# Last batch's output norm and residual sum moved between engines in three stages of a transformer kernel

## The edit

In the three stages the residual sum (stages 1, 5 and 6), the norm of the output (5 and 6) and the norm of the sum (1) of the last batch alone are issued on VectorE. GpSimd keeps the inverse root of the variance. All other batches are computed as before.

```diff
@@ stage 1, differential_attention: GpSimd, step(b, s, live)
-                if s == 12 and -1 in live:
+                if s == 12 and -1 in live and 0 in live:
                     add_residual(ref(b, -1))
...
-                if s == 15 and -1 in live:
+                if s == 15 and -1 in live and 0 in live:
                     norm_sum(ref(b, -1))
@@ stage 1: VectorE
+            def add_last(b):
+                dve.wait_ge(res_loaded.sem, res_loaded.at(b, 16))
+                dve.wait_ge(y_normed.sem, y_normed.at(b, 1))
+                nc.vector.tensor_tensor(x_res[:, :, :], x_res[:, :, :], y[:, :, :], ALU.add).then_inc(y_ready.sem, 1)
+
+            def norm_last(b):
+                roots_sum.wait(dve, b, 0)
+                for t in range(NT):
+                    last = normalise(nc, y[:, t, :], x_res[:, t, :], mv_y, rstd_y, t)
+                last.then_inc(normed_ready.sem, 1)
...
                         if s == 12:
                             for t in range(NT):
                                 norm_output(ref(b, -1), t)
+                            if 0 not in live:
+                                add_last(ref(b, -1))
                         if s == 14:
                             for t in range(NT):
                                 sum_stats(ref(b, -1), t)
+                            if 0 not in live:
+                                norm_last(ref(b, -1))
@@ stage 5, gated_ffn: GpSimd
             following.ahead_gpsimd(pool)
             if LAST:
-                norm_output(B - 1)
+                roots.step(pool, B - 1, 0, rstd_y[:, :], mv_y[:, :, 1], EPS, neg_half[:, :])
@@ stage 5: VectorE
+            def norm_last(b):
+                roots.wait(dve, b, 0)
+                dve.wait_ge(stored.sem, stored.at(b - 1, 16))
+                for t in range(NT):
+                    last = normalise(nc, out_sb[:, t, :], yn[:, t, :], mv_y, rstd_y, t)
+                last.then_inc(normed.sem, 1)
+                dve.wait_ge(normed.sem, normed.at(b, 1))
+                dve.wait_ge(x_res_in.sem, x_res_in.at(b, 16))
+                nc.vector.tensor_tensor(out_sb[:, :, :], out_sb[:, :, :], x_res[:, :, :], ALU.add).then_inc(y_ready.sem, 1)
+
             if LAST:
                 output_stats(B - 1)
+                norm_last(B - 1)
@@ stage 6, diffusion_attention: GpSimd, drain(b)
                 following.ahead_gpsimd(pool)
-                norm_output(b - 1)
+                roots.step(pool, b - 1, 1, rstd[:, :], mv[:, :, 1], EPS, neg_half[:, :])
+                standing_wait(pool, roots.ready.sem, roots.ready.at(b - 1, 2), passed_pool.sem)
@@ stage 6: VectorE
+            def norm_last(b):
+                roots.wait(dve, b, 1)
+                for t in range(NT):
+                    last = normalise(nc, y[:, t, :], h[:, t, :], mv, rstd, t)
+                last.then_inc(y_normed.sem, 1)
+                dve.wait_ge(y_normed.sem, y_normed.at(b, 1))
+                nc.vector.tensor_tensor(x_res[:, :, :], x_res[:, :, :], y[:, :, :], ALU.add).then_inc(y_ready.sem, 1)
...
             def drain(b):
                 for s in range(STEPS):
                     step(b, s, (-1,))
...
+                norm_last(b - 1)
```

## The program it belongs to

```python
ln = lambda v: (v - v.mean(-1)) * rsqrt(v.var(-1) + 1e-5)
x1 = X + ln(diff_attention(ln(X)));  h1 = ln(x1)      # stage 1 (normed for stage 2)
...                                                   # stages 2 to 4
x2 = x1 + ln(y2 + gated_ffn(y2))                      # stage 5, second gated network
h  = ln(x2)                                           # stage 6, diffusion attention
h  = h + token_diffusion(ln1(h))
h  = h + channel_diffusion(ln2(h))
x3 = x2 + ln(h)
...                                                   # stage 7, mixture of experts
```

## Baseline

| | |
|---|---|
| median of three runs | 4143.86 us (4141.88 to 4153.07) |
| profiled execution, its time and its span | 4166.02 us, 4164.3 us |
| mean granted TensorE clock in it | 0.945 |
| PE, DVE, ACT, POOL busy (share of the span) | 89%, 57%, 43%, 40% |

### Its profile

One profiled execution on the slowest core, in us unless ns is written; L12 is line 12 of the kernel. 1 busy time (PEld: TensorE's weight loads), 2 busy tenths in 40 slices (PEclk: granted clock), 3 DMA queues, 4 the chain that ended last, 5 costly groups with the idle time before them and its releaser, 6 DMA issues. The chain is left out here.

```text
span 4164.3 us, 60620 instructions
## 1 busy us (share of the span) xinstructions
PE 3688.5 (89%) x17520; PEld 2214.7 (53%) x17520; DVE 2371.9 (57%) x6484; ACT 1794.2 (43%) x4090; POOL 1670.5 (40%) x1891
## 2 busy tenths in 40 slices
PE   6999999999869999899899989868999999658995
PEld 3556655565535555555455555534555555345664
DVE  6677777677555564233556633426666666355556
ACT  2445544445435555211455541114555555303444
POOL 2343434333366675001666632321222221265664
PEclk9999999999889999999999999978999999859997
DMA  6555765566211111354011121123222222048994
GB/s 105 71 77 65 96 83 79 68 86 81 50 53 36 40 50 53 137 198 173 26 41 50 38 76 51 61 64 75 62 59 67 62 52 53 24 142 291 311 296 132
DMA packets 224948, 378.27 MB, mean 91 GB/s; under 512 B 39212, under 2 KB 156401, under 8 KB 218321
## 3 DMA queue, kind: packets, MB, share of 16 engines
q1 hardware_dynamic: 208832, 352.04, 36.0%
q0 software_dynamic: 6480, 17.77, 1.1%
q10 hardware_dynamic: 9408, 5.78, 0.5%
HBM read 170.16 MB, written 85.26 MB: 61 GB/s over the span
## 5 line engine op out<-in xcount | busy, mean ns | idle before, releaser
L758 DVE CUSTOM_DVE_ANT_0 a_ps<-a_ps,a_mask 128x128 f32<-128x128 f32 (+3 forms) x1024 | 479.9, 513 | 197.7 <-PE a_ps L513 179.7
L368 POOL TENSOR_SCALAR_AFFINE_SELECT a_probs_c<-a_probs_c 128x256 f32<-128x256 f32 (+1 forms) x384 | 188.1, 506 | 669.8 <-ACT a_probs_c L663 669.1
L2479 ACT ACTIVATE c_probsT<-c_ps 128x512 f32<-128x512 f32 x512 | 298.8, 601 | 332.8 <-PE c_ps L2301 323.7
L2618 DVE TENSOR_REDUCE c_neg_max<-c_ps 128x1 f32<-128x512 f32 x512 | 337.1, 684 | 155.8 <-PE c_ps L2289 154.4
L663 ACT ACTIVATE a_probs_c<-a_ps 128x512 f32<-128x512 f32 x640 | 345.1, 602 | 102.1 <-PE a_ps L531 70.0
L513 PE MATMUL a_ps<-a_packed_qk 65*128 65x128 f32 (+3 forms) x1024 | 339.5, 375 | 46.8 <-DVE a_maxima L758 26.8
L1094 POOL TENSOR_TENSOR w_probs<-w_probs,w_inv 128x1024 f32<-128x1024 f32 x128 | 242.5, 1895 | 334.6 <-DVE w_inv L1457 334.6
L549 PE MATMUL a_ps<-a_probs_c,a_v 128*64 128x512 f32 (+3 forms) x2048 | 320.1, 457 | 1.0 <-POOL a_probs_c L368 0.8
L531 PE MATMUL a_ps<-a_packed_qk 67*128 67x512 f32 (+3 forms) x1024 | 289.1, 345 | 1.9 <-DMA a_packed_qk<-a_max_half 1.8
L1349 ACT ACTIVATE w_probs<-w_ps_s,w_neg_max 128x256 f32<-128x256 f32 x512 | 236.3, 479 | 67.3 <-DVE w_neg_max L1452 66.6
L2289 PE MATMUL c_ps<-c_packed_qk 68*128 68x512 f32 x512 | 254.2, 501 | 11.6 <-DVE c_neg_max L2618 7.2
(11 more groups left out here) (347 smaller groups left out, 8060.8 us busy)
## 6 DMA issues: line engine op xcount, KB each, us to landing
a_packed_qk<-a_halves SPq DMA_DIRECT2D x512, 128.0 KB, 4.5
d_w<-in_L_ffn_second SPq DMA_DIRECT2D x71, 516.0 KB, 5.1
d_w<-in_L_ffn_first SPq DMA_DIRECT2D x71, 512.0 KB
rows_dram<-f_zeros SPq DMA_DIRECT2D x8, 4128.0 KB
c_packed_qk<-c_halves SPq DMA_DIRECT2D x256, 128.0 KB, 2.3
w_v<-w_v_next SPq DMA_DIRECT2D x16, 1024.0 KB, 4.6
d_rows<-rows_dram SPq DMA_DIRECT2D x71, 129.0 KB
y_dram<-w_out SPq DMA_DIRECT2D x16, 512.0 KB, 3.3
```

Source lines behind the costliest of these rows:

```text
L758: last = nc.vector.tensor_tensor_reduce(tile, tile, mask[:, (NT - 1 - i) * P:], 1.0, -3e38, ALU.add, ALU.max, accum_out=maxima_of[:, hd // ...
L2479: nc.scalar.activation(probsT[:, q % 2, r, :], ps_again[u % 2][:, :], ACT.Exp).then_inc(exp_done.sem, 1)
L2618: nc.vector.tensor_reduce(neg_max[:, g % 2, 0, s % GS:s % GS + 1], bank("s", s)[:, :], AX.X, ALU.max, negate=True).then_inc(max_ready.sem, 1)
```

## On the chip

The kernel needs nearly the same time, 0.3% less.

The changed kernel takes 4136.79 us (median of 19 runs, 4126.9 to 4150.07); the kernel before, run beside it as often, 4149.72 us (4141.88 to 4156.9). The ratio is 0.997, with a 95% interval of 0.9964 to 0.9977: by the ratio 12.4 us less, between 9.5 and 14.9 us (the two medians differ by 12.9).

What follows compares the result with a forecast made beforehand. The prediction took the serial chain ending each of three stages, with nothing overlapping it, to count in full. Operations and gaps gave 3 x (4.59 + 0.15) = 14.2 us less, so 4129.7 us, range 4120 to 4138 us.

Steps and rivals of the forecast that it cites:

- Nothing overlaps the stage ends: At the three stage ends one VectorE and GpSimd chain leads to the last store; every microsecond removed comes off the kernel.
- A norm of four tiles gives 3.47 us, a sum 1.12 us: Last batch at each stage end: norm 4.85 to 1.38 us, sum 2.34 to 1.22 us, together 4.59 us a stage.
- Hand-overs and gaps shrink by 0.15 us a stage: Engine-to-engine steps and GpSimd gaps at stage ends, 0.18 and 0.22 us, shrink to some 0.1 us each.
- In stage 1 the store of the residual sum lands in time and takes nothing back: Stage 1 end: store issued about 1148.8 us, landed by 1153.1, just before the norm ends at about 1153.8.
- Clock: At stage boundaries, one slice's granted clock at 0.7 instead of 0.9 costs 30 us, making 4160 us; slower by over 0.3%: 0.03.

## Review

### Why the prediction was right

The change takes the last batch's layer norm and residual sum from GpSimd and gives them to VectorE, at the ends of three stages. The main cause of the measured outcome, 12.4 us less (9.5 to 14.9), is that these ends are one serial chain from the last matmul to a store, with a barrier behind it and nothing beside it. The stretch from the last matmul of a stage to the first of the next fell from 19.97 to 15.13, from 16.36 to 11.83 and from 16.95 to 11.61 us, together 14.7 us.

- *Nothing overlaps the stage ends, so each microsecond counts in full, although TensorE is busy 89% of the span.* This held. With the chains made 43.9 us longer, by norming four times over on GpSimd, the kernel took 39.8 us more (31.5 to 48.6). With the work left on VectorE but done four times over, so that the chains were nearly as long as before, the gain was gone (ratio 1.0004, 0.9991 to 1.0018, against 0.997). So it is the length of the chain that counts, and not which engine is relieved.
- *A norm of four tiles gives 3.47 us, a sum 1.12 us.* Both durations came as read: the norm went from 4.85 to 1.38 us and the sum from 2.34 to 1.22 us in all three places (1.23 in stage 1). With the norms alone moved the stage ends were 11.26 us shorter, with the sums alone 3.48 us. The Trainium skill, "VectorE: DVE Perf Modes", in the section on the TRN2 errata, gives (N+151)/0.96 ns for an fp32 sum of N elements a partition, from which an estimate for 1024 elements is 1224 ns; the trace agrees with its 1.22 us.
- *Hand-overs and gaps shrink by 0.15 us a stage.* This was a little low, though inside the 0.1 to 0.3 us given with it: up to the last store the chains lost 14.46 us, of which 3 x 4.59 = 13.77 us are the operations, so the gaps gave 0.23 us a stage. The largest part is the gap within GpSimd between the inverse root and the norm, 0.22 us in stages 1 and 6, against 0.04 us from GpSimd's root to VectorE's norm. The remaining 0.25 us lie behind the store, where the stretch to the next matmul varies by up to 0.45 us between executions of unchanged code.
- *In stage 1 the store of the residual sum lands in time and takes nothing back.* This held: the normed store was issued at 1148.19 us, 0.03 us after the norm ended, and the stretch behind it stayed at 4.48 us. The reason given was mis-sized: the prediction took 4.3 us for a store to land and so left 0.7 us to spare, but the trace of the changed kernel has it landed 2.9 us after its issue, and SyncE then waited another 2.0 us for the norm. In stage 1 of the kernel before, 4.3 us is what passed from the last store's issue at 1158.64 us, barrier included, to the next stage's first transfer at 1162.92 us.
- *Clock.* The way to end slower was a lower clock behind a stage end, priced as if the time there went up as the clock goes down. The clock did move, from 0.76 to 0.68 in the first 100 us of stage 6, which at that price makes 100 x (0.76/0.68 - 1) = 11.8 us more. But stage 6 took 836.2 us in place of 838.0 us, so no such cost is seen, in a stage that took 831.6 to 839.8 us over six profiled executions. With the norm four times over on GpSimd, after an idle stretch of 31.2 us, the same place had 0.78.
- *The time, 4129.7 us in a range of 4120 to 4138.* Against the 4143.86 us given, that was 0.34% less; measured was 0.3% (0.23% to 0.36%). The absolute time came out at 4136.79 us, inside the range but only 1.2 us from its upper end, since more runs of the kernel before put it at 4149.72 us and not at 4143.86. From there the same 14.2 us less would have made 4135.5 us. So the gain was well sized, and that the absolute time still fell into the range was partly luck.

What the prediction could not know is how little the two profiles alone would say: their spans differ by 29.2 us, of which 14.7 us are the stage ends. The other 14.5 us are in code that did not change, and the profiled execution of the kernel before, with 4166.02 us, was itself 16.3 us above the median of its timed runs. In six profiled executions such stretches scattered by 7 to 12 us each; stage 7 alone took 518.8 us in the profile of before and 507.0 to 510.4 us in the other five, none of which changes it. What stays open is a few microseconds: with the sums alone moved, the trace shows 3.48 us less at the stage ends, but the timed ratio was 1.0005 (0.9994 to 1.0017), which shows no gain. With the norms alone moved it was 0.9984 (0.9969 to 0.9998), and the two together make about 4.5 us less and not 12.4. In the time, then, the size of the whole is shown, and of its split only that the norms bring some of it.

### What to carry to other kernels

Look at the ends of stages and not at the shares of busy time: where a barrier stands behind a chain of small operations, put each one on the engine that does it fastest, even on one that is the busier engine in the steady state. In this kernel such a change was worth, within the noise, what it took off the durations in the chain, read row by row between the last matmul of one stage and the first of the next. When two profiles are compared, compare the same stretches, as unchanged ones can differ by as much as the whole gain. Ten timed runs left intervals of 5 to 6 us to either side, so a part of the gain as small as 3.5 us cannot be told from them.

### What the runs showed of the hardware

GpSimd's cost an element was not the same for the two operations. Norming 256 elements a partition (subtract and multiply by a value of each partition) took it 1.21 us, while adding two tensors of 1024 elements took 2.34 us: 4.7 ns against 2.3 ns an element, though the sum reads two tensors and the norm one. The norm comes in four instructions and the sum in one, but a fixed cost of each instruction explains little of it: the same kind of operation on 4 elements a partition took GpSimd 0.23 us, and with all of that taken off, the norm still has, as an estimate from these rows, (1.21 - 0.23)/256 = 3.8 ns an element. VectorE took 1.38 us for four such norms and 1.22 us for the sum, so the norm gains a factor of 3.5 by the move and the sum one of 1.9. The Trainium skill, "GPSIMD Engine Reference", in the section on performance versus the Vector engine, has the sum at 1.96 times VectorE's time for 2048 elements, and the trace comes near it at 1024; for the norm the measured factor is nearly twice as large.

Repeating dependent operations on one engine by way of a semaphore cost little: 16 norms in four linked groups took 5.63 us on VectorE, 0.11 us above 4 x 1.38 us, and 19.64 us on GpSimd, 0.24 us above 4 x 4.85 us.
